# Splitting the half loads of the input fields into DMAs of unequal partition counts

**Trace summary.** The page is one execution under the profiler, slowest core; times in us unless marked ns, Lnnn a source line. Parts: engine busy times, 40 slices in busy tenths (PEclk is TensorE's granted clock), DMA queues, the critical chain, the costliest instruction groups (busy, mean ns, idle before and its releaser), DMA issues.

```text
span 691.3 us, 9274 instructions
## 1 busy us (share of the span) xinstructions
PE 588.5 (85%) x3704; PEld 310.1 (45%) x3704; DVE 469.8 (68%) x586; ACT 215.7 (31%) x246; POOL 282.7 (41%) x158
## 2 busy tenths in 40 slices
PE   6989999898979889888988989888888988989870
PEld 3445554534445354444534444453444534445340
DVE  2768878676766767677676775867677676776760
ACT  3442333322323223332332223323232332223220
POOL 0002645353443535445444444435435444444430
PEclk9999999999999999999999999999999999999995
DMA  8998999999999999999999999999999999999993
GB/s 327 421 426 360 391 429 423 429 421 430 428 418 432 420 428 420 422 431 419 430 421 431 426 419 433 420 432 414 423 430 416 433 408 434 410 419 431 418 420 159
DMA packets 22913, 285.20 MB, mean 413 GB/s; under 512 B 2544, under 2 KB 2544, under 8 KB 10608
## 3 DMA queue, kind: packets, MB, share of 16 engines
q1 hardware_dynamic: 21312, 282.08, 97.1%
q10 hardware_dynamic: 1584, 2.88, 1.1%
HBM read 24.90 MB, written 260.05 MB: 412 GB/s over the span
## 4 chain that ended last, share of the span: by engine, by line
DMA 62%; PE 21%; DVE 9%; POOL 2%; ACT 1%; issue 1%; DVEq 0%; SPq 0%; ACTq 0%
DMA out_dram<-w_stage 56%; PE proj L286 17%; DVE w_stage L396 8%; DMA out_dram<-out_chunk 6%; PE turned L264 2%; PE turned L248 2%; POOL w_stage L366 1%; ACT w_stage L333 1%; DVE out_chunk L396 1%; ACT s_turned L325 1%; DMA v<-emb_dram 0%; POOL out_chunk L366 0%; ACT out_chunk L333 0%; SPq L207 0%; DVEq L403 0%
## 5 line engine op out<-in xcount | busy, mean ns | idle before, releaser
L286 PE MATMUL proj<-w_turned,s_turned 64*128 64x320 f32 (+15 forms) x2944 | 518.7, 479 | 72.9 <-DVE out_chunk L396 42.5
L396 DVE TENSOR_TENSOR out_chunk<-proj,v 128x768 f32<-128x768 f32 (+15 forms) x401 | 338.8, 885 | 166.5 <-PE proj L286 102.7
L286 PEld LDWEIGHTS proj<-w_turned,s_turned 64*128 64x128 f32 x2944 | 246.0, 187 | 294.2 <-issue 108.6
L366 POOL TENSOR_TENSOR out_chunk<-out_chunk,v 128x1024 f32<-128x1024 f32 (+5 forms) x120 | 229.8, 1915 | 327.8 <-ACT out_chunk L333 327.8
L333 ACT COPY out_chunk<-proj 128x1024 f32<-128x1024 f32 (+5 forms) x120 | 109.3, 911 | 274.8 <-PE proj L286 143.0
L396 DVE TENSOR_TENSOR w_stage<-proj,v 128x896 f32<-128x896 f32 (+7 forms) x185 | 131.1, 759 | 35.4 <-DMA out_dram<-w_stage 30.9
L325 ACT COPY s_turned<-turned 128x1024 f32<-128x1024 f32 x64 | 64.8, 1013 | 91.7 <-PE turned L264 90.3
L264 PEld LDWEIGHTS turned<-identity,v 128*128 128x128 f32 x512 | 55.5, 142 | 44.7 <-issue 44.7
L366 POOL TENSOR_TENSOR w_stage<-w_stage,v 128x640 f32<-128x640 f32 (+2 forms) x30 | 52.0, 1732 | 57.3 <-ACT w_stage L333 57.3
L264 PE MATMUL turned<-identity,v 128*128 128x128 f32 x512 | 70.7, 282 | 4.8 <-DMA v<-emb_dram 4.7
L333 ACT COPY w_stage<-proj 128x640 f32<-128x640 f32 (+2 forms) x30 | 25.1, 838 | 62.9 <-PE proj L286 59.2
## 6 DMA issues: line engine op xcount, KB each, us to landing
out_dram<-out_chunk SPq DMA_DIRECT2D x16, 2688.0 KB, 19.6
out_dram<-out_chunk SPq DMA_DIRECT2D x16, 2432.0 KB, 19.4
out_dram<-out_chunk SPq DMA_DIRECT2D x16, 2304.0 KB, 22.3
out_dram<-out_chunk SPq DMA_DIRECT2D x9, 2912.0 KB, 22.5
out_dram<-out_chunk SPq DMA_DIRECT2D x8, 3040.0 KB, 22.4
out_dram<-w_stage SPq DMA_DIRECT2D x8, 3040.0 KB, 22.5
out_dram<-w_stage SPq DMA_DIRECT2D x7, 2912.0 KB, 22.6
out_dram<-out_chunk SPq DMA_DIRECT2D x8, 2496.0 KB, 19.7
```

Source lines behind the costliest of these rows:

```text
L286: last = pe.matmul(proj[:, t % UNITS, half, at * HD:(at + n) * HD], s_turned[rows, window // TURNED, window % TURNED, :], w_turned[rows, p ...
L366: nc.gpsimd.tensor_tensor(product, product, v[b][:, padded(j, n)], ALU.mult).then_inc(relief_ready, 1)
L396: last = nc.vector.tensor_tensor(by_parity(chunk(r, b, t)[:, to:to + n * D]), proj[:, t % UNITS, :, at * HD:(at + n) * HD], by_parity(v[b] ...
```

**Starting point.**

- time, median of 3 runs: 694.55 us (694.52 to 695.1)
- the profiled execution: its time, its span: 693.53 us, 691.3 us
- busy, of the span: TensorE matmul 85%, VectorE 68%, GpSimd 41%, ScalarE 31%
- DMA, mean over the span: 285.20 MB, 413 GB/s
- chain that ended last: DMA 62%, TensorE 21%, VectorE 9%
- field loads: 30 transfers of 512.0 KB, 20.3 us from issue to landing

**Task.**

```python
def reference(r_feature_emb, L0_rec_W):      # (2048, 32, 64) float32, (496, 64, 64) float32
    PAIRS = np.array(list(combinations(range(32), 2)), dtype=np.int32)
    v_i = r_feature_emb[:, PAIRS[:, 0], :]
    v_j = r_feature_emb[:, PAIRS[:, 1], :]
    proj = jnp.einsum('bpd,ped->bpe', v_i, L0_rec_W)
    return proj * v_j                         # (2048, 496, 64) float32
```

**Patch.** Each half load of a tile's fields is issued as several DMAs over consecutive partitions: 112, 4, 4, 4 and 4 for tiles 1 to 14, and 112, 6, 5 and 5 for tile 15. The parts of tiles 1 to 14 add to one semaphore per half and buffer; those of the last tile have a semaphore each. TensorE waits for all parts at the same place. The first tile's loads, the weight loads and the stores are as before.

```diff
--- before.py
+++ after.py
@@ -20,6 +20,8 @@
 RELIEF_EVERY = 4
 V_FIRST = 8
 FIRST_TURN = 6
+V_PARTS = [112, 4, 4, 4, 4]
+V_PARTS_LAST = [112, 6, 5, 5]
 
 
 def cut_steps(fields, most):
@@ -141,6 +143,7 @@
         w_loaded = [sem(f"w_loaded{k}") for k in range(W_STAGES)]
         v_first_loaded = [sem(f"v_first_loaded{k}") for k in range(2)]
         v_loaded = [[sem(f"v_loaded{b}_{h}") for h in range(2)] for b in range(2)]
+        v_last_loaded = [[sem(f"v_last_loaded{h}_{k}") for k in range(len(V_PARTS_LAST))] for h in range(2)]
         w_bank_turned = sem("w_bank_turned")
         w_bank_kept = sem("w_bank_kept")
         group_turned = [sem(f"group_turned{g}") for g in range(NG)]
@@ -209,13 +212,25 @@
         @block.sync
         def _(sp):
 
+            def load_v_part(s, h, row, n):
+                return sp.dma_start(v[s % 2][row:row + n, padded(h * F // 2, F // 2)],
+                                    emb_rows[s, row:row + n, cols(h * F // 2, F // 2)])
+
             def tile(r, b, last=False):
                 s = 2 * r + b
                 for c, ts in enumerate(chunks):
                     h = c - 1 if is_first(r, b) else c
                     if h in (0, 1) and not last:
-                        sp.dma_start(v[1 - b][:, padded(h * F // 2, F // 2)],
-                                     emb_rows[s + 1, :, cols(h * F // 2, F // 2)]).then_inc(v_loaded[1 - b][h], 16)
+                        if s + 1 < TILES - 1:
+                            row = 0
+                            for n in V_PARTS:
+                                load_v_part(s + 1, h, row, n).then_inc(v_loaded[1 - b][h], 16)
+                                row += n
+                        else:
+                            row = 0
+                            for n, part_loaded in zip(V_PARTS_LAST, v_last_loaded[h]):
+                                load_v_part(s + 1, h, row, n).then_inc(part_loaded, 16)
+                                row += n
                     sp.wait_ge(unit_read[max(t for t in ts if not relieved(r, b, t))], s + 1)
                     if any(relieved(r, b, t) for t in ts):
                         sp.wait_ge(relief_ready, relieved_before(r, b, ts[-1] + 1))
@@ -276,8 +291,13 @@
                     pe.wait_ge(unit_read[t - UNITS + NS], s)
                 if turn_after.get(t) == NG and not last_tile:
                     nr, nb = following(r, b)
-                    for half_loaded in v_loaded[nb]:
-                        pe.wait_ge(half_loaded, (nr + nb) * 16)
+                    if isinstance(nr, int) and 2 * nr + nb == TILES - 1:
+                        for parts in v_last_loaded:
+                            for part_loaded in parts:
+                                pe.wait_ge(part_loaded, 16)
+                    else:
+                        for half_loaded in v_loaded[nb]:
+                            pe.wait_ge(half_loaded, (nr + nb) * 16 * len(V_PARTS))
                 for i, _, n, at in steps[t]:
                     pair = first_pair[t] + at
                     for half in range(2):
```

**Outcome.** Slower: a run takes 0.72% more time than it did.

| | before | after |
|---|---|---|
| time, median | 695.1 us (9 runs, 694.24 to 697.59) | 699.72 us (9 runs, 697.57 to 703.92) |
| ratio to before | | 1.0072, 95% interval 1.0047 to 1.0096 |
| the profiled execution: time, span | 693.53 us, 691.3 us | 703.92 us, 701.7 us |
| packets of SyncE's queue | 21312 | 21792 |

The change makes the kernel 0.72% slower, by 4.6 us in the medians.

What follows compares the result with a forecast made beforehand. The prediction took the DMA engines as the bound, one laggard setting the end. Four loaded engines end near 680.5 + 13.7 = 694 us of span, time about 697; with some absorbed, 696 us, range 688.5 to 700.

Steps and rivals of the forecast that it cites:

- slower and faster at 0.43 and 0.41: Whole kernel: chances 0.43 for slower and 0.41 for faster by over 0.2%; faster meant the relieved laggard ends at 690 us.
- one DMA engine sets the end: End of the run: one DMA engine of sixteen runs some 10 us behind the others and sets the end.
- the slack from which the forecast took 3 us of loss: Near the end: four engines pay 13.7 us from 680.5 us, ending near 694 us of span, 3 us past 691.3.
- the slowest engine is relieved, and the four loaded ones end last: Half loads: the laggard, if among the twelve losing 30 rows, saves 4.7 us; four engines gain about 88 rows, 13.7 us.
- The price of a row: DMA engines: a 4 KB row costs about 0.156 us, from the queue's mean 26.3 KB per us and engine.
- SyncE's further issues fit in its waits: SyncE's queue: the extra issues, 1.19 us for a full load, fit in its waits.

**Why the prediction had the direction right and the size wrong.**

**The result, and its main cause.** The change makes the kernel 4.6 us (0.72%) slower. The four DMA engines that carry the 4-row parts have become the last, and the last of them sets the pace: 42.0 us a tile in the trace, where the slowest engine took 41.3 before. What the forecast left out of that is the cost of the DMAs themselves. Five parts that leave every engine its 8 rows cost 4.6 us too (699.08 against 694.47 us, ratio 1.0064, interval 1.005 to 1.0078; the change 1.0072, 1.0047 to 1.0096, and once more 1.0087, 1.0067 to 1.0106). The equal totals don't show that the moved rows net nothing: with even parts the last engine is one alone, with the change it is two of the four loaded ones. How the change's loss divides between rows and DMAs is open. The forecast of 696 us had 1.5 us of loss, a third of it; and it had slower and faster at 0.43 and 0.41, so that the direction came out right is in part luck.

**That one DMA engine sets the end: right, and more than that.** The forecast read from the end of the trace that one engine of sixteen is 10 us late. The completion increments show that it doesn't just end late. It falls back all along, at 41.3 us a tile where the fastest needs 40.2, and from about 450 us on it is 11 us behind and no further: from there on the first engine takes 41.3 us a tile too, which fits four output buffers that all wait for the last. The pace of the slowest engine is 41.3 to 41.4 us a tile before, about 42.0 with the change. Those 10 us at the end, the slack from which the forecast took 3 us of loss, are by that reading what the ring lets an engine fall back, and not all that the others could have given. (TensorE's busy time, read as 86 to 87 us in 100, is 85.7 to 86.4 in the rows, which changes nothing.)

**That the slowest engine is relieved, and the four loaded ones end last: right, and seen.** It was forecast to be among the twelve that lose a row. In the kernel before with 8-byte DMAs of 4 rows added, the four engines of these DMAs are 5 us or more ahead of the slowest once it is 11 us behind. In the trace of the change the last four are the four with the small parts, 5.0, 6.2, 10.3 and 10.6 us behind in a half load near 484 us, and none of the twelve is more than 1.6 us behind. With 112, 8 and 8 partitions eight engines gain a row a half load and the kernel takes 701.71 us, 7.0 us above before; with 120 and 8 it takes 701.36 us, though one engine is freed of all its rows of the load. So the slowest is among the eight that the 8-row DMAs use (with 112, 8 and 8 it gives three increments to a half load) and is not the one left out of the 120. The Trainium skill ("DMA: Bandwidth & Descriptors", section "Why a DMA increments its semaphore by 16 and not by 1") says that a DMA from SyncE uses the largest number of engines up to 16 that divides its rows, the lowest-numbered ones. The trace agrees on the number: 480 further completion packets for 112, 4, 4, 4, 4 and 112, 6, 5, 5, and 7 a half load for 120 and 8. That they are the lowest-numbered no run here shows. The Trainium skill, again "DMA: Bandwidth & Descriptors", in "Latency and other measured facts", says that engines 7 and 15 are usually slower than the others; its guess at the cause, which it calls uncertain, is one that holds for DMAs issued from GpSimd alone, and this kernel has none. By the lowest-numbered rule, 7 would fit with what was seen, and 15 would not, since the 120-row DMA frees it. The traces don't number the engines.

**The price of a row: not refuted, but not the whole bill.** The forecast charged the four loaded engines 88 rows at 0.156 us, 13.7 us, and nothing for the DMAs that bring them. This is the step that failed. Five even parts raise the slowest engine's pace by 0.3 to 0.5 us a tile (41.66 to 41.85 us), with the same rows on it. For the four engines of the change that comes on top of 6 rows a tile. Between the half loads issued at 187 and 271 us each of the four, taken by rank, falls back by 1.6 to 1.9 us a tile against the first engine, where its 8 rows more than a relieved engine has are 1.25 us at the forecast's price; with the 8-byte DMAs in their place two or three of the four fall back by 0.1 us at most and the others by 0.5 to 1.1. So the fastest of the four pay at least 0.25 us a tile beyond the rows, an estimate across executions. In the trace of the change two engines are 10 to 12 us back from store 48 on, and the pace of the last is 0.6 to 0.7 us a tile above before's. The DMAs cost even when they carry nothing: 120 of them with four rows of 8 bytes, added to the kernel before, took it to 696.89 us (+0.33%, 0.21 to 0.44).

**That SyncE's further issues fit in its waits: wrong in the trace; what it costs is shown for the 8-byte DMAs only.** A DMA of 4 rows takes SyncE about 1.1 us, as long as one of 128 rows, and one store a tile is held up by 0.2 to 2.0 us (from 100 us on it goes out 5.8 to 7.6 us after the one ahead of it, against 5.6 us). With three of the DMAs moved behind the next store nothing is held up. With the 8-byte DMAs that gained nothing (ratio 1.004 against 1.0033). With five even parts it gained 0.4 us (698.67 against 699.08 us, within the intervals), but there the late loads had become 36% of the chain that ended last, which may hide a gain.

**What stays open.** With the uneven parts of the change the same move gained much: 696.31 us, 1.0024 (1.0009 to 1.004), where the change has 1.0072 and 1.0087. Either a held store costs only when four engines are loaded beyond the rest, or the relief of the slowest engine counts once the four fall back less; the run also made the late loads part of the chain of waits (37%), so it can't tell these apart. No kernel moved rows without adding DMAs, so what the rows alone cost isn't shown. Why added DMAs of 32 bytes slow a run by 2.2 to 3.2 us when its slowest engine about keeps its pace (41.3 to 41.5 us a tile, 41.3 to 41.4 before) was not found either.

**What to carry to other kernels.**

When all DMA engines are busy throughout, cutting a transfer into smaller DMAs isn't free, even if it leaves every engine the same bytes: here 118 further DMAs that moved no row between engines cost about 4.6 us of 695. To shift load between DMA engines, first find out which is slow: add a little load to a group and see whether the time moves, and read from the completion times of the stores how far the last engine stands behind, and since when. Where a group of engines carries more DMAs than the rest, the number of increments of each engine tells whether the last is one of them. A mean busy share of 1.00 said nothing of that here.

**What the runs showed of the hardware that was not expected.**

- The sixteen DMA engines aren't equally fast under the same load: over the stores 12 to 36 of the kernel before the engine that lands last needs 41.34 us a tile and the first 40.22, 2.7% less.
- Issuing a DMA from SyncE in the middle of the run took 1.05 to 1.2 us in the median with 4, 16 or 128 rows of 4 KB and with 4 rows of 8 bytes, while a store of 128 rows of 18 to 24 KB took 0.33 to 0.37 us. It isn't the shape alone: the first full load took 0.43 us, and the store right behind the five parts 1.07 us in the median.
- The mean duration of a packet that reads 4 KB went from 167 ns in whole half loads to 202 ns in five even parts, with the median at 159 ns in both.
- When one engine carries all the DMAs of a half load, its completion increments stand 0.18 to 0.2 us apart, so that their number tells which group an engine belongs to, though the trace doesn't number the engines.
- 120 rows went over 15 engines, by the count of completion packets (21522 against 21312), so this part, which isn't a multiple of 16 rows, left an engine out.
